# Weighing as four-cycle float32 matmuls in a fused axial-attention and MLP kernel

## The edit

Rows and transposed probabilities are kept whole, as float32. Each weighing product is one plain float32 matmul, 8 in a step, where 24 float32r ones stood. The high and low parts of the rows (ScalarE, GpSimd) go. The transposed probabilities are taken out of PSUM by one copy per half: the first by ScalarE, the second by VectorE. The next rows are loaded once the weighing that read the old ones is done, and the loads stand in another order on the queue. The two tiles that late MLP blocks borrowed from the rows' parts become tiles of their own.

```diff
-        xt_hi = sb("xt_hi", [P, 2, SEQ, P], F32R)
-        xt_lo = sb("xt_lo", [P, 2, SEQ, P], F32R)
-        pt_hi = [sb(f"pt{k}_hi", [P, 2, NH * L], F32R) for k in range(2)]
-        pt_lo = [sb(f"pt{k}_lo", [P, 2, NH * L], F32R) for k in range(2)]
+        pt = [sb(f"pt{k}", [P, 2, NH * L]) for k in range(2)]
...
             def rows(q, hs, br, blk):
-                sp.wait_ge(xthi_made, 2 * q + hs + 1)
-                sp.wait_ge(xtlo_made, 2 * q + hs + 1)
+                sp.wait_ge(z_done, 4 * q + 2 * hs + 2)
                 load_rows(hs, br, blk)
...
                 if later:
-                    for hs in range(2):
-                        rows(q, hs, later[0], 2 * later[1] + hs)
                     columns_of(2 * q + 1, 1, later[0], 2 * later[1] + 1)
+                    rows(q, 0, later[0], 2 * later[1])
                 if after:
                     columns_of(2 * q + 2, 0, after[0], 2 * after[1])
+                if later:
+                    rows(q, 1, later[0], 2 * later[1] + 1)
...
-            def weigh(s, hs):
-                pe.wait_ge(xthi_made, s + 1)
-                pe.wait_ge(xtlo_made, s + 1)
+            def weigh(q, hs):
+                s = 2 * q + hs
+                pe.wait_ge(xt_in[hs], 32 * q + 32)
                 for kk in range(2):
-                    pe.wait_ge(pthi_made, 2 * s + kk + 1)
-                    pe.wait_ge(ptlo_made, 2 * s + kk + 1)
+                    pe.wait_ge(pt_made[kk], s + 1)
                     if kk == 0 and known(s):
                         pe.wait_ge(o_out, 4 * s)
                     for pair in range(2):
-                        for n, (x_part, p_part) in enumerate(((xt_lo, pt_hi), (xt_hi, pt_lo), (xt_hi, pt_hi))):
-                            for sq in range(2):
-                                at = slice(PAD * sq, PAD * sq + L)
-                                to = ps_z[2 * kk + sq][:, 0:2 * NH * L].rearrange("p (n a i) -> p n a i", a=2, i=LQ)
-                                last = mm(to[:, :, pair, :], x_part[at, hs, 2 * kk + pair, :],
-                                          p_part[kk][at, pair, :].rearrange("p (n i) -> p n i", i=LQ),
-                                          start=(n == 0), stop=(n == 2))
+                        for sq in range(2):
+                            at = slice(PAD * sq, PAD * sq + L)
+                            to = ps_z[2 * kk + sq][:, 0:2 * NH * L].rearrange("p (n a i) -> p n a i", a=2, i=LQ)
+                            last = mm(to[:, :, pair, :], xt[at, hs, 2 * kk + pair, :],
+                                      pt[kk][at, pair, :].rearrange("p (n i) -> p n i", i=LQ), start=True, stop=True)
                     last.then_inc(z_done, 1)
...
-            def rows_hi(q, hs):          # ScalarE, 128x512 a step
...
-            def probs_hi(s):             # ScalarE, both halves
-                for kk in range(2):
...
+            def probs_out(s):
+                act.wait_ge(pt_done, 2 * s + 1)
+                if known(s):
+                    act.wait_ge(z_done, 2 * s - 1)
+                nc.scalar.activation(pt[0][:, :, :].rearrange("p a (h m i) -> p (a h) m i", m=NH, i=LQ),
+                                     probs_of(ps_pt[0]), ACT.Copy).then_inc(pt_made[0], 1)
...
-            def probs_lo(s):             # VectorE, both halves
-                for kk in range(2):
...
+            def probs_out(s):
+                dve.wait_ge(pt_done, 2 * s + 2)
+                if known(s):
+                    dve.wait_ge(z_done, 2 * s)
+                nc.vector.tensor_copy(pt[1][:, :, :].rearrange("p a (h m i) -> p (a h) m i", m=NH, i=LQ),
+                                      probs_of(ps_pt[1])).then_inc(pt_made[1], 1)
...
-            def rows_lo(j, hs):          # GpSimd, 128x512 a step
```

More of the change, by code:

```diff
@@ L111, in axial_block_kernel @@
         mo = sb("mo", [P, FT, BLK], F32R)
+        nethi_late = sb("nethi_late", [P, T, BLK], F32R)
+        netlo_late = sb("netlo_late", [P, T, BLK], F32R)
         stage = ay[:, 0:T * 4 * NH * P].rearrange("p (b w h c) -> p b w h c", b=T, w=4, h=NH)
@@ L160, in axial_block_kernel @@
         xlo_made = sem("xlo_made")
-        xthi_made = sem("xthi_made")
-        xtlo_made = sem("xtlo_made")
         u_done = sem("u_done")
@@ L173, in axial_block_kernel @@
         pt_done = sem("pt_done")
-        pthi_made = sem("pthi_made")
-        ptlo_made = sem("ptlo_made")
+        pt_made = [sem("pt0_made"), sem("pt1_made")]
         z_done = sem("z_done")
@@ L208, in axial_block_kernel @@
         cphi_late, cplo_late = x_hi[:, :, :], x_lo[:, :, :]
-        nethi_late, netlo_late = (w[:, :, :, :].rearrange("p a b c -> p (a b c)")[:, 0:T * BLK]
-                                  .rearrange("p (t n) -> p t n", t=T) for w in (xt_hi, xt_lo))
         x_tails = [x_tail, xs]
@@ L531, in phase @@
                 scores(s + 1, 1)
-                weigh(s, 0)
+                weigh(q, 0)
                 if later is not None:
@@ L551, in phase @@
                     scores(s + 1, 0)
-                weigh(s, 1)
+                weigh(q, 1)
                 if later is not None:
@@ L655, in columns_hi @@
                 nc.scalar.activation(x_hi[:, hs, :], xs[:, hs, :], ACT.Copy).then_inc(xhi_made[hs], 1)
-            def rows_hi(q, hs):
[L658 to L662, removed]
             def exps(s):
@@ L669, in exps @@
                                      score[:, :, :].rearrange("p h n -> p (h n)"), ACT.Exp).then_inc(exped, 1)
-            def probs_hi(s):
-                for kk in range(2):
[L673 to L677, removed]
+            def probs_out(s):
[4 more added lines that the diff above has]
+                                     probs_of(ps_pt[0]), ACT.Copy).then_inc(pt_made[0], 1)
             def z_out(s, hs, buf):
@@ L755, in phase @@
                     project_out(s, 3, *prev)
-                probs_hi(s + 1)
+                probs_out(s + 1)
                 if c is not None and known(c):
@@ L772, in phase @@
                     query_out(s + 2, 3, later[0])
-                    rows_hi(q + 1, 0)
                     if after:
                         columns_hi(q + 2, 0)
-                    rows_hi(q + 1, 1)
                 project_out(s, 0, *cur)
@@ L795, in _ @@
                 query_out(1, m, br0)
-            rows_hi(0, 0)
-            rows_hi(0, 1)
             columns_hi(1, 0)
-            probs_hi(0)
+            probs_out(0)
             act.wait_ge(ulo_prep, 2 * T)
@@ L876, in row_products @@
                                         ALU.mult).then_inc(prob_made, 1)
-            def probs_lo(s):
-                for kk in range(2):
[L880 to L886, removed]
+            def probs_out(s):
[4 more added lines that the diff above has]
+                                      probs_of(ps_pt[1])).then_inc(pt_made[1], 1)
             def weighed_lo(s, hs, buf):
@@ L968, in phase @@
                     hidden_hi(c - 1, 3, 1)
-                probs_lo(s + 1)
+                probs_out(s + 1)
                 s = 2 * q + 1
@@ L1025, in _ @@
             softmax_b(0)
-            probs_lo(0)
+            probs_out(0)
             dve.wait_ge(bias_prep, 2)
@@ L1068, in columns_lo @@
                                         ALU.subtract).then_inc(xlo_made, 1)
-            def rows_lo(j, hs):
[L1071 to L1075, removed]
             def scale_mlp(n):
@@ L1151, in phase @@
                 if later:
-                    rows_lo(2 * q + 2, 0)
                     if after:
                         columns_lo(q + 2, 0)
-                    rows_lo(2 * q + 3, 1)
             columns_lo(0, 0)
             columns_lo(0, 1)
-            rows_lo(0, 0)
-            rows_lo(1, 1)
             columns_lo(1, 0)
```

## What the kernel has to compute

```python
def _mha(x, qw, qb, kw, kb, vw, vb, pw, pb, rel):      # x: (8, 128, 56, 56), 4 heads of 128
    q, k, v = conv1x1 of x, each split into heads       # (B, H, heads, 128, W)
    att = einsum('bhndi,bhndj->bhnij', q, k) * 128 ** -0.5
    att = softmax(att + bias, axis=-1)
    out = einsum('bhnij,bhndj->bhnid', att, v)          # "weighing"
    return conv1x1(pw, pb, out) + x

ax, ay = split(x, 2, axis=1)
ax = _mha(ax, ...)                                      # along rows
ay = _mha(ay.transpose(0, 1, 3, 2), ...).transpose(0, 1, 3, 2)   # along columns
net = conv1x1(cp_w, cp_b, concatenate([ax, ay], axis=1)) * ls1 + x
h = gelu(conv1x1(m1_w, m1_b, net))
out = conv1x1(m2_w, m2_b, h) * ls2 + net
```

## Where the time went without the edit

| | before |
|---|---|
| median of 3 executions | 1805.17 us (1804.94 to 1806.16) |
| the profiled execution's own time | 1809.43 us |
| its span in the profile | 1806.5 us |
| VectorE busy | 1477.1 us (82%) |
| ScalarE busy | 1217.2 us (67%) |
| GpSimd busy | 727.9 us (40%) |
| granted TensorE clock | 0.995 of full speed |

### Its profile

One profiled execution on the slowest core, in us unless ns is written; L12 is line 12 of the kernel. 1 busy time (PEld: TensorE's weight loads), 2 busy tenths in 40 slices (PEclk: granted clock), 3 DMA queues, 4 the chain that ended last, 5 costly groups with the idle time before them and its releaser, 6 DMA issues.

```text
span 1806.5 us, 52428 instructions
## 1 busy us (share of the span) xinstructions
PE 1770.6 (98%) x18208; PEld 1647.8 (91%) x18208; DVE 1477.1 (82%) x2110; ACT 1217.2 (67%) x2396; POOL 727.9 (40%) x568
## 2 busy tenths in 40 slices
PE   7989999999999999999999999999999999999999
PEld 5778999999999999999999999999999999999877
DVE  5888888888888888888888888888888888888865
ACT  4766767677776767676767767676767677776631
POOL 1343343434343444434343434444343434343343
PEclk9999999999999999999999999999999999999999
DMA  4111121111212121211112121212121121212111
GB/s 135 42 43 53 48 72 47 59 63 56 66 51 71 46 76 46 74 47 64 53 56 66 54 68 51 71 46 76 46 66 51 57 65 56 66 51 73 41 53 51
DMA packets 62336, 107.23 MB, mean 59 GB/s; under 512 B 8528, under 2 KB 42320, under 8 KB 62288
## 3 DMA queue, kind: packets, MB, share of 16 engines
q1 hardware_dynamic: 62144, 106.56, 19.0%
q10 hardware_dynamic: 144, 0.02, 0.0%
HBM read 80.86 MB, written 25.69 MB: 59 GB/s over the span
## 4 chain that ended last, share of the span: by engine, by line
PE 91%; DVE 6%; issue 1%; DMA 1%; POOL 1%; ACT 0%; SPq 0%; DVEq 0%; ACTq 0%; POOLq 0%
PE ps_mlp L371 11%; PE ps_mlp L373 11%; PE ps_s L411 11%; PE ps_mlp L372 11%; PE ps_z L444 8%; PE ps_z L371 6%; PE ps_z L373 6%; PE ps_z L372 6%; PE ps_s L371 6%; PE ps_z L426 5%; PE ps_s L373 5%; PE ps_s L372 5%; DVE z_lo L892 1%; DVE score L854 1%; DVE score L845 1%
## 5 line engine op out<-in xcount | busy, mean ns | idle before, releaser
L1067 POOL TENSOR_TENSOR x_lo<-xs,x_hi 128x448 fp32r<-128x448 f32 x112 | 149.4, 1334 | 502.3 <-DVE x_hi L839 502.3
L685 ACT ACTIVATE z_hi<-ps_z 128x448 fp32r<-128x448 f32 x448 | 207.6, 551 | 140.5 <-PE ps_z L444 140.5
L649 ACT ACTIVATE u<-ps_s,u_bias 128x448 f32<-128x448 f32 x448 | 272.2, 650 | 24.8 <-PE ps_s L373 24.7
L883 DVE TENSOR_TENSOR pt_lo<-ps_z,pt_hi 128x448 fp32r<-128x448 f32 x224 | 129.6, 619 | 151.2 <-ACT pt_hi L676 151.2
L371 PE MATMUL ps_z<-z_hi,o_lo 128*128 128x224 f32 x896 | 246.2, 275 | 7.1 <-DVE z_lo L892 7.1
L1072 POOL TENSOR_TENSOR xt_lo<-xt,xt_hi 128x512 fp32r<-128x512 f32 x112 | 185.7, 1659 | 165.5 <-ACT xt_hi L661 165.5
L892 DVE TENSOR_TENSOR z_lo<-ps_z,z_hi 128x448 fp32r<-128x448 f32 x448 | 247.4, 614 | 0.0
L372 PE MATMUL ps_z<-z_lo,o_hi 128*128 128x224 f32 x896 | 247.3, 276 | 0.0
L373 PE MATMUL ps_z<-z_hi,o_hi 128*128 128x224 f32 x896 | 247.3, 276 | 0.0
L411 PEld LDWEIGHTS ps_s<-xs,u 128*56 128x56 f32 x7168 | 195.7, 133 | 17.2 <-issue 17.2
L411 PE MATMUL ps_s<-xs,u 128*56 128x56 f32 x7168 | 210.4, 217 | 0.0
(11 more groups left out here) (139 smaller groups left out, 4818.9 us busy)
## 6 DMA issues: line engine op xcount, KB each, us to landing
xs<-xseq SPq DMA_DIRECT2D x112, 224.0 KB, 2.6
xt<-xtok SPq DMA_DIRECT2D x224, 112.0 KB
x_tail<-xtail SPq DMA_DIRECT2D x53, 448.0 KB, 3.5
out<-net SPq DMA_DIRECT2D x106, 224.0 KB, 2.0
xs<-xtail SPq DMA_DIRECT2D x3, 448.0 KB, 3.4
out<-u SPq DMA_DIRECT2D x6, 224.0 KB, 1.9
ay<-wq SPq DMA_DIRECT2D x2, 256.0 KB, 4.0
ay<-wk SPq DMA_DIRECT2D x2, 256.0 KB, 4.8
```

Source lines behind the costliest of these rows:

```text
L649: nc.scalar.activation(u[:, :, h, :], ps_un[h % 2][:, 0:BLK].rearrange("p (s i) -> p s i", i=L), ACT.Identity, bias=u_bias[:, br, h:h + 1] ...
L685: nc.scalar.activation(weighed(z_hi, buf, 2 * hs + kk, sq), weighed_ps(kk, sq), ACT.Copy).then_inc(made, 1)
L1067: nc.gpsimd.tensor_tensor(x_lo[:, hs, :], xs[:, hs, :], x_hi[:, hs, :].bitcast(F32), ALU.subtract).then_inc(xlo_made, 1)
```

## Expected

TensorE, busy 98% of the span, was taken as the bound; 0.25 us more a weighing over 112 steps adds 28 us to 1805, and a possible stagger less returned waits gives about 1838 us, between 1822 and 1868 us.

## On the chip

Run time went up by 1.3%.

| | before | after |
|---|---|---|
| median | 1805.01 us (1804.57 to 1806.16, 6 runs) | 1828.21 us (1821.28 to 1834.32, 6 runs) |
| ratio | | 1.0127, 95% interval 1.0099 to 1.0154 |
| span of the profiled execution | 1806.5 us | 1832.5 us |
| granted TensorE clock | 0.995 | 0.997 |

The change makes the kernel 23 us slower.

What follows compares the result with a forecast made beforehand.

Steps and rivals of the forecast that it cites:

- What bounds the kernel: Whole kernel: TensorE, busy 98% of the span, hides the other engines' work; relieving them pays only through TensorE's little idle time.
- the forecast's rival: Weighing stays at about 1.5 us, shorter queues take some 10 of TensorE's 36 us idle: 1795 us; faster had chance 0.06.
- The main cause: Weighing on TensorE: four times 0.40 us, 1.58 us, replace twelve times 0.11 us, 1.33 us; 0.25 us more a step, 28 us.
- The overlap of the partition groups: Weighing: plain float32 matmuls on the two partition groups still overlap, as the scores' 64 instructions in 1.80 us show.
- The forecast's worse rival: Weighing: float32 matmuls on different partitions do not overlap, 3.2 us each, 200 us more, about 2010 us; one chance in twelve.
- The size of one instruction: Weighing: one of a plain float32 matmul's two instructions takes 0.20 us for 224 columns, scaled from 0.45 us for 512.
- The stagger: Weighing: a matmul's two instructions issue one after the other, so pairs may be offset by one, up to 0.2 us a step.
- a few us of waits given back: TensorE's waits: shorter ScalarE and VectorE queues may return a few us, set against the stagger.

## Review

### Why the prediction was right, and what was off in it

The time was forecast as 1838 us, within 1822 to 1868 us, slower with a chance of 0.89; 1828.2 us was measured, where the kernel before took 1805.0 us.

**What bounds the kernel: right.** The forecast held that TensorE bounds the kernel and that taking work off the other engines gives back only a few us. With the relief alone (24 float32r matmuls a weighing kept, but the low parts and the rows of all steps but the first two left out of them), the kernel took 1803.96 us against 1805.06 us before, a ratio of 0.9994 (0.9984 to 1.0004). ScalarE's freed time partly went into waiting for the weighing: 200.2 us of idle time ahead of its copy, before 140.5 us. TensorE's own idle time hardly moved, from 35.9 us to 33.8 us, so the forecast's rival, a weighing that stays at 1.5 us and shorter queues that give back some 10 us of this idle time, did not come.

**The main cause: right.** The kernel is slower because a weighing costs TensorE more as 8 plain float32 matmuls than as 24 float32r ones: 1.72 us instead of 1.53 us, 20.7 us in all. With the plain matmuls alone and the work of the other engines kept, the kernel took 1824.41 us, a ratio of 1.0108 (1.0091 to 1.0125): 19.4 us of the 23.2 us lost. A plain float32 matmul is two instructions of 0.189 us for 224 columns; at the granted clock of 1.00 (2.4 GHz) that is two cycles a column each, four a matmul. Three float32r matmuls of 0.111 us cost 0.33 us for each pair on the two partition groups, two plain instructions 0.38 us. The weight loads do not set the 0.189 us: their records are about as long in both kernels, 0.187 and 0.188 us, and the float32r matmuls follow at 0.111 us with them. The page "FP8 and Floating Point Precision" of the Trainium skill (TensorE Precision Notes) speaks of four passes through the array for true float32; the trace shows two instructions that together take four cycles a column, which agrees in the sum.

**The overlap of the partition groups: right, though inferred from another case.** The forecast took it from the scores, whose plain float32 matmuls overlap. But neighbouring scores differ in their output partitions, while the weighing's differ in their input partitions; in plain float32 no row of before showed that these overlap. With all weighing matmuls put on partitions 0 to 55 (the other half of the rows and probabilities left out) a weighing took 3.22 us and the kernel 1989.49 us in its one run, so the overlap is worth 1.5 us a step. The forecast's worse rival, 3.2 us a weighing and about 2010 us without overlap, had the right size.

**The size of one instruction: 5% too large.** This term of the sum, the time of one instruction of a plain float32 matmul, was scaled from 512-column instructions of the setup, 0.45 us each, to 0.20 us for 224 columns; 0.189 us was measured. Over eight such times and 112 steps that is about 8 us. The added 0.25 us a weighing was really 0.185 us.

**The stagger: did not come.** Up to 0.2 us a step was allowed for the instructions of a matmul issued one behind the other; it is what lifts the forecast from 1833 us (1805 and 28) to about 1838 us, less a few us of waits given back. In the changed kernel both groups start within 7 ns. With the loops swapped, both matmuls of one group first, a stagger of 0.1 us appeared and the kernel took 1835.5 us.

**Not foreseen: the spacing of other matmuls.** In the profiled execution the 448-column float32r matmuls after each weighing stand for long stretches 0.206 us apart instead of 0.200 us, 8.1 us more in all. The plain matmuls alone do not bring it: with them, and all the other engines' work kept, the same 1.72 us weighing was followed by the 0.200 us spacing. Nor does the relief alone: its excess over 0.200 us was 9.1 us in all, before 9.4 us. With both together it stood in both profiles of the changed kernel, whose times spread from 1820.7 to 1834.3 us, and in that of the kernel with all weighings on the same partitions (17.4 us of excess); with the loops swapped it followed one weighing in four (11.3 us). What selects it was not found.

So the mechanism was right, and part of the closeness is luck: a weighing priced too high and a stagger that did not come were partly made up by a term that the forecast did not have.

### What to carry to other kernels

Where TensorE is busy 98% of the span, price a change by its matmuls first: here 333 us of other engines' busy time (187 on GpSimd, 105 on ScalarE, 41 on VectorE) were taken away without a gain that could be measured. Three float32r products are cheaper than one plain float32 product of 224 columns (0.33 us against 0.38 us a pair), so dropping the high and low parts pays only where the engine that makes them is the bound. Matmuls of 56 rows belong on different partition groups: that saved 1.5 us of 3.2 us in each weighing, and taking the groups in turn instead of one behind the other another 0.1 us.

### What the runs showed of the hardware

- Two groups of input partitions (0 to 55 and 64 to 119) do not keep a common order. With the two loops of the weighing swapped, so that four instructions of one group stand ahead in the source, the other group's first one started 14 ns after the first. The order still cost 0.10 us a weighing, where the second group's weights were loaded late.
- A plain float32 instruction of 224 columns costs 0.189 us with 56 rows, where two cycles a column are 0.187 us. A float32r matmul of 448 columns costs 0.013 us or more beyond its 0.187 us of columns, and a 224-column float32r pair 0.111 us, where 224 columns are 0.093 us. The split form pays such a surplus three times, which is why four cycles a column lose so little to three.
- The same 448-column matmuls run at 0.200 or at 0.206 us apart, steadily over dozens of phases of one execution. Before had 1256 of 4505 such gaps above 0.2035 us, the changed kernel 2457 of 4494. What decides it was not found.
